# Norm tiles and gate/up steps moved across two stage borders of a one-layer language-model tower, with front work placed elsewhere

## What was changed

The first three norm slots (`EARLY`) are done inside attention slots 35 to 37, and the remaining ones follow. The exponentials' two buffers change places, so that the last group isn't in the tiles that the early norm slots write. The first three steps of cell 0 (`AHEAD`) are done inside norm slots 16 to 18, and the loop of cell 0 begins with step 3. The casts of the first two weight tiles, which stood ahead of the norm slots on GpSimd, now stand in slots 5 and 7. In the front, GpSimd fills `vx` ahead of the gathers and no longer behind them; the third bf16 part of two projections is made by VectorE and no longer by GpSimd; the columns of `Ms` are put in order by the product that makes them (three products of 128 columns for one of 384), so that one masked copy stands for three; one set of stack loads is issued by ScalarE; and the output bias is loaded and split in attention slots 18 to 21 on VectorE and no longer in the front on ScalarE and VectorE.

```diff
-            return hres[:, 9, S:2 * S] if n == 0 else hres[:, 4, 0:S]
+            return hres[:, 9, S:2 * S] if n == 0 else flat[:, 0:S]
...
+        EARLY = 3
         def tiles(slot, lag):
-            for s in range(NT + lag):
+            for s in range(EARLY, NT + lag):
                 slot(s, s, 0)
+        def early_tile(u):
+            return u - (NU + EARLY) if NU + EARLY <= u < NU + 2 * EARLY else None
...
-            return (exa, exb)[u // HG % 2][:, u % HG]
+            return (exb, exa)[u // HG % 2][:, u % HG]
...
+        AHEAD = 3
+        def first_k(r):
+            return AHEAD if r == 0 else 0
+        def ahead_k(s):
+            return s - NT if NT <= s < NT + AHEAD else None
...
@@ gpsimd
+            pool.memset(vc[:, :, E:E + 1], 1.0).then_inc(vx_ones, 1)
+            pool.memset(vc[:, :, E + 1:VC], 0.0).then_inc(vx_ones, 1)
             pool.wait_ge(ids_in, 16)
             gather(0, 9)
...
-            pool.wait_ge(Bs_in, 16 * TERMS)
-            pool.memset(vc[:, :, E:E + 1], 1.0).then_inc(vx_ones, 1)
-            pool.memset(vc[:, :, E + 1:VC], 0.0).then_inc(vx_ones, 1)
             rstd1(2)
-            low_part(2)
-            low_part(3)
...
-            pool.wait_ge(pv_ps, NG)
-            for k in range(2):
-                cast(k, k, wgu[:, 0, k, :])
+            def tile_and_cast(s, r, i):
+                norm_slot(s, r, i)
+                if s == 5 or s == 7:
+                    if s == 5:
+                        pool.wait_ge(pv_ps, NG)
+                    cast((s - 5) // 2, (s - 5) // 2, wgu[:, 0, (s - 5) // 2, :])
...
@@ scalar
-            act.wait_ge(bo_in, 16)
-            act.activation(boparts[:, 0, :], bo[:, 0, :], ACT.Copy).then_inc(bohi_made, 1)
...
+            load_stack(act, 1, 0, 4, qk_in[0])
...
+            def rescale(s, a, k):
+                act.wait_ge(gate_ps, s * HALVES + 2 * k + 2)
+                act.activation(bank(0, 2), bank(0, 2), ACT.Copy, scale=cur[:, a, k:k + 1])\
+                    .then_inc(gate_scaled, 1)
+                act.wait_ge(up_ps, s * HALVES + 2 * k + 2)
+                act.activation(bank(2, 2), bank(2, 2), ACT.Copy, scale=cur[:, a, KD + k:KD + k + 1])\
+                    .then_inc(up_scaled, 1)
...
+            def head_and_tile(u):
+                head_slot(u)
+                if early_tile(u) is not None:
+                    norm_slot(early_tile(u), early_tile(u), 0)
+            heads(head_and_tile)
+            def tile_and_rescale(s, r, i):
+                norm_slot(s, r, i)
+                if ahead_k(s) is not None:
+                    if ahead_k(s) == 0:
+                        act.wait_ge(cur_set, 1)
+                    rescale(0, 0, ahead_k(s))
...
@@ vector
-                for x in range(3):
-                    c = slice(x * HD, (x + 1) * HD)
-                    i = dve.scalar_tensor_tensor(out=Ms[0:KS, c].rearrange("p (e h) -> p h e", h=H),
...
+                dve.scalar_tensor_tensor(out=Ms[0:KS, :], in0=Mpart[:, 1, :], scalar=rmask[0:KS, 1:2], in1=Mres,
+                                         op0=ALU.mult, op1=ALU.add).then_inc(Ms_step, 1)
...
             residue(3, 7)
+            low_part(2)
+            low_part(3)
             values(1, 3)
...
+                elif 18 <= u < 22:
+                    bo_parts(u - 18)
...
@@ tensor
-                i = pe.matmul(bank(7)[0:KS, 0:MC], Bc[:, k, :, :], wqkv[:, k, :], start=(k == 0), stop=(k == KD - 1))
+                for m in range(3):
+                    c = slice(m * HD, (m + 1) * HD)
+                    i = pe.matmul(bank(7)[0:KS, c].rearrange("p (e h) -> p h e", h=H), Bc[:, k, :, :], wqkv[:, k, c],
+                                  start=(k == 0 and m == 0), stop=(k == KD - 1), skip_group_check=True)
...
+            def head_and_tile(u):
+                head_slot(u)
+                if early_tile(u) is not None:
+                    if early_tile(u) == 0:
+                        pe.wait_ge(max_made, 2 * NU)
+                    elif early_tile(u) == 1:
+                        pe.wait_ge(wo_in, 16)
+                        pe.wait_ge(Bs_in, 16 * TERMS)
+                        pe.wait_ge(Bsb_in, 48)
+                    else:
+                        pe.wait_ge(ex_made, NU * TB)
+                    norm_slot(early_tile(u), early_tile(u), 0)
...
+            def tile_and_steps(s, r, i):
+                norm_slot(s, r, i)
+                if ahead_k(s) is not None:
+                    if ahead_k(s) == 0:
+                        pe.wait_ge(xlo_made, NT)
+                    steps(0, 0, 0, ahead_k(s), ahead_k(s) + 1)
+            def slot(s, r, i):
+                if r == 1:
+                    pe.wait_ge(xlo_made, NT * 2)
+                    pe.wait_ge(h_made, NT)
+                steps(s, r, i, first_k(r), KD)
```

More of the change, by code:

```diff
@@ L142, in lm_tower_kernel, with boparts @@
         brow = hres[0:1, NT - 11, 0:2 * MC].rearrange("p (j c) -> p j c", j=2)
[L143 to L148, removed]
+        bparts = hres[0:1, 2, :].bitcast(BF16)[:, 0:3 * MC].rearrange("p (j c) -> p j c", j=3)
+        bo = hres[0:1, 8, :]
+        bo01 = hres[0:1, 9, :].bitcast(BF16).rearrange("p (j c) -> p j c", j=2)
+        bo2 = hres[0:1, NT - 2, 0:D // 2].bitcast(BF16)
+        def boparts(j):
+            return bo2 if j == 2 else bo01[:, j, :]
+        Bres = hres[0:R, 4, :]
+        Bparts = hres[0:R, 8:10, :].rearrange("p a c -> p (a c)").bitcast(BF16)[:, 0:3 * D]\
             .rearrange("p (j c) -> p j c", j=3)
@@ L151, in lm_tower_kernel @@
         Mpart = hres[0:KS, 3, MC:2 * MC].bitcast(BF16).rearrange("p (j c) -> p j c", j=2)
-        ds_ld = hres[0:IT, NT - 14, :]
+        ds_ld = flat[0:IT, 7 * D:8 * D]
         qkd = nc.dram_tensor("qkd", (NB, 2, 3, P, S), BF16, kind="Internal").ap()
@@ L218, in lm_tower_kernel @@
         boparts_made = sem("boparts_made")
-        bohi_made = sem("bohi_made")
-        bores_made = sem("bores_made")
+        bo_step = sem("bo_step")
         Bc_made = sem("Bc_made")
@@ L383, in _ @@
             sp.dma_start(brow[:, 0, 0:3 * HD], qkv_b).then_inc(bias_in, 16)
+            sp.wait_ge(wqkv_in, 16)
             sp.dma_start(hres[:, NT - 1, D // 2:D // 2 + 2 * IT * KD].rearrange("p (b c) -> p b c", b=NBLK),
@@ L386, in _ @@
             sp.dma_start(ds_ld, dn_s).then_inc(sall_in, 16)
-            sp.dma_start(bo[:, 0, :], wo_b.partition_broadcast(1)).then_inc(bo_in, 16)
             sp.wait_ge(chain, 4)
@@ L398, in _ @@
             sp.dma_start(woT, wo_T).then_inc(wo_in, 16)
-            sp.wait_ge(boparts_made, 1)
-            for j in range(3):
-                sp.dma_start(Bs[KS + j:KS + j + 1, :], boparts[:, j, :]).then_inc(Bsb_in, 16)
             def store_parts(i):
-                if i < 2:
+                if i < 4:
                     sp.wait_ge(part30_made, i + 1)
                 else:
-                    sp.wait_ge(part3_made, i - 1)
+                    sp.wait_ge(part3_made, i - 3)
                 sp.dma_start(qkd[i // 2, i % 2].rearrange("j p s -> p j s"), part[:, i % 2, :, :])\
@@ L412, in _ @@
             store_parts(1)
-            for i in range(2):
-                load_stack(sp, i, 0, 4, qk_in[0])
+            load_stack(sp, 0, 0, 4, qk_in[0])
             for i in range(2):
@@ L425, in _ @@
                     load_stack(sp, i, 0, H, qk_in[b])
+            sp.dma_start(bo, wo_b.partition_broadcast(1)).then_inc(bo_in, 16)
+            sp.wait_ge(boparts_made, 1)
+            for j in range(3):
+                sp.dma_start(Bs[KS + j:KS + j + 1, :], boparts(j)).then_inc(Bsb_in, 16)
             def load(n, odd, src):
@@ L495, in low_part @@
                                    ALU.subtract).then_inc(part3_made, 1)
+            vc = vx.rearrange("p t b h c -> p (t b h) c")
+            pool.memset(vc[:, :, E:E + 1], 1.0).then_inc(vx_ones, 1)
+            pool.memset(vc[:, :, E + 1:VC], 0.0).then_inc(vx_ones, 1)
             pool.wait_ge(ids_in, 16)
@@ L502, in _ @@
             gather(13, NT)
-            pool.wait_ge(Bs_in, 16 * TERMS)
-            vc = vx.rearrange("p t b h c -> p (t b h) c")
-            pool.memset(vc[:, :, E:E + 1], 1.0).then_inc(vx_ones, 1)
-            pool.memset(vc[:, :, E + 1:VC], 0.0).then_inc(vx_ones, 1)
             rstd1(2)
-            low_part(2)
-            low_part(3)
             def head_slot(u):
@@ L519, in head_slot @@
                     pool.tensor_tensor(np_[:, 1, :], m, np_[:, 0, :], ALU.subtract).then_inc(nparts_made, 1)
-                if u == 0:
+                if u == 1:
                     rstd1(3)
@@ L525, in head_slot @@
                         low_part(2 * b + m)
-            heads(head_slot)
             def cast(n, odd, dst):
@@ L588, in norm_slot @@
                                        ALU.add, ALU.mult).then_inc(xs_made, 1)
-            pool.wait_ge(pv_ps, NG)
-            for k in range(2):
-                cast(k, k, wgu[:, 0, k, :])
[L593 to L596, removed]
+            def head_and_tile(u):
```

(73 more changed lines are left out.)

## What the kernel has to compute

```python
h = einsum('bsr,dr->bsd', A.T[x], B) * 2                     # 2048 tokens, rank 16
y = layernorm(h)
qk = (y @ Wqk_w.T + Wqk_b).reshape(b, n, H, E, 2)
v  = (y @ Wv_w.T + Wv_b).reshape(b, n, H, E)
attn = softmax(einsum('bhqd,bhkd->bhqk', q, k)) / sqrt(128)
h = h + (attn @ v) @ Wo_w.T + Wo_b
y = layernorm(h)
gate = silu(y @ dequant(gate_q, gate_s).T)                   # one scale per 128 inputs
h = h + (gate * (y @ dequant(up_q, up_s).T)) @ dequant(down_q, down_s).T
```

## Where the time went without the edit

| | |
|---|---|
| time, median of 3 runs | 1430.14 us (1427.73 to 1431.78) |
| profiled execution, its own time | 1428.58 us |
| its span | 1426.8 us |
| busy in the span | TensorE 1390.5 us, VectorE 978.8, ScalarE 1080.8, GpSimd 379.7 |
| TensorE busy, 160 to 170 us and 170 to 180 us | 8.58 and 7.38 us of 10, granted clock 1.00 and 0.83 |
| TensorE busy, 225 to 230 us and 230 to 235 us | 2.20 and 3.58 us of 5, granted clock 0.87 and 0.50 |
| TensorE busy, 250 to 255 us | 4.43 us of 5, granted clock 1.00 |
| ScalarE rescale of gate or up (L711, L714) | 1088 ns each |
| three masked copies into `Ms` (L834) | 1.91 us |
| GpSimd fill of the value tile `vx` (L506) | 1.76 us, from 30.02 us on |
| GpSimd cast of one weight tile (L533) | about 1.0 us |

### Its profile

How to read it: one execution, slowest core, us unless ns; L and a number is a source line. 1 busy time by engine, 2 the same in 40 slices (tenths; PEclk the granted TensorE clock), 3 DMA queues, 4 the chain that set the end, 5 groups by cost and what they waited for, 6 DMA issues and landing times.

```text
span 1426.8 us, 20821 instructions
## 1 busy us (share of the span) xinstructions
PE 1390.5 (97%) x6679; PEld 634.0 (44%) x6679; DVE 978.8 (69%) x1465; ACT 1080.8 (76%) x1177; POOL 379.7 (27%) x487
## 2 busy tenths in 40 slices
PE   7899898999999999999999999999999999999997
PEld 5323253344444444444444444444444444444445
DVE  7887484466667676667666666766676677667667
ACT  2688566877877877787787778777877877787782
POOL 6211153221222122122212212221222122122217
PEclk7999998999999999999999999999999999999999
DMA  4820043101110110111011101101110111111236
GB/s 128 191 60 1 0 163 133 45 16 44 45 44 29 44 44 23 35 44 44 29 44 44 32 27 44 44 29 44 44 38 21 44 44 34 40 44 48 115 119 236
DMA packets 30163, 82.03 MB, mean 57 GB/s; under 512 B 5538, under 2 KB 9955, under 8 KB 29552
## 3 DMA queue, kind: packets, MB, share of 16 engines
q1 hardware_dynamic: 29616, 81.45, 17.7%
q0 software_dynamic: 512, 0.13, 0.1%
HBM read 61.37 MB, written 19.92 MB: 57 GB/s over the span
## 4 chain that ended last, share of the span: by engine, by line
PE 93%; DVE 3%; ACT 2%; issue 1%; POOL 1%; DMA 0%; DVEq 0%; ACTq 0%; POOLq 0%
PE banks L1406 27%; PE banks L1407 27%; PE banks L1393 27%; PE banks L1235 2%; PE banks L1275 2%; PE banks L1336 2%; PE banks L1222 2%; PE banks L1349 1%; ACT banks L714 1%; PE banks L1259 1%; PE banks L1374 1%; PE banks L1334 1%; PE banks L1179 1%; DVE hres L1062 1%; DVE nmax L990 0%
## 5 line engine op out<-in xcount | busy, mean ns | idle before, releaser
L1062 DVE SCALAR_TENSOR_TENSOR hres<-banks,cur,hres 128x512 f32<-128x512 f32 x864 | 630.1, 749 | 315.7 <-PE banks L1393 315.0
L1406 PE MATMUL banks<-xT,wreg 128*128 128x512 f16 x1792 | 681.2, 380 | 3.6 <-ACT banks L714 1.8
L1407 PE MATMUL banks<-xT,wreg 128*128 128x512 f16 x1792 | 680.9, 380 | 0.0
L711 ACT ACTIVATE banks<-banks,cur 128x1024 f32<-128x1024 f32 x392 | 426.5, 1088 | 159.2 <-PE banks L1407 159.2
L1393 PE MATMUL banks<-zT,wreg 128*128 128x512 f16 x1792 | 532.8, 379 | 0.0
L714 ACT ACTIVATE banks<-banks,cur 128x1024 f32<-128x1024 f32 x392 | 426.6, 1088 | 80.8 <-PE banks L1407 79.8
L1406 PEld LDWEIGHTS banks<-xT,wreg 128*128 128x128 f16 x1792 | 175.3, 98 | 228.9 <-DVE sums L1078 10.1
L1407 PEld LDWEIGHTS banks<-xT,wreg 128*128 128x128 f16 x1792 | 175.7, 98 | 205.5 <-issue 1.8
L1393 PEld LDWEIGHTS banks<-zT,wreg 128*128 128x128 f16 x1792 | 175.3, 98 | 206.3
L548 POOL CAST zT<-sums 128x512 f16<-128x512 f32 x112 | 68.6, 612 | 721.4 <-DVE sums L1078 721.4
L550 POOL TENSOR_TENSOR zT<-sums,zT 128x512 f16<-128x512 f32 x112 | 129.7, 1158 | 9.0
(11 more groups left out here) (157 smaller groups left out, 613.6 us busy)
## 6 DMA issues: line engine op xcount, KB each, us to landing
qst<-gu_q SPq DMA_DIRECT2D x56, 512.0 KB, 3.3
qst<-dn_q SPq DMA_DIRECT2D x28, 512.0 KB, 4.4
hkeep<-hres SPq DMA_DIRECT2D x16, 512.0 KB, 2.7
xT<-hkeep SPq DMA_DIRECT2D x8, 512.0 KB, 7.3
out<-xT SPq DMA_DIRECT2D x16, 256.0 KB, 3.0
qkd<-hres SPq DMA_DIRECT2D x8, 384.0 KB, 3.2
wreg<-hkeep SPq DMA_DIRECT2D x5, 512.0 KB, 8.0
out<-wreg SPq DMA_DIRECT2D x10, 256.0 KB, 2.1
```

The costliest lines, as they stand in the source:

```text
L711: act.activation(bank(0, 2), bank(0, 2), ACT.Copy, scale=cur[:, a, k:k + 1])\
L1062: dve.scalar_tensor_tensor(out=av, in0=ps, scalar=sc, in1=av, op0=ALU.mult, op1=ALU.add)\
L1406: pe.matmul(bank(2 * m + h), w, xT[:, 2 * p + h, k, 0, :], start=(k == 0), stop=False, skip_group_check=k > 0)
L1407: pe.matmul(bank(2 * m + h), w, xT[:, 2 * p + h, k, 1, :], start=False, stop=True, skip_group_check=k > 0)\
```

## Forecast, written ahead of the run

TensorE was taken to wait at both stage borders for a chain over other engines, its clock falling. Gains of 6.5 + 2.5 + 1.5 = 10.5 us off 1430.1 gave a forecast of 1419.8 us, range 1414.5 to 1425.0.

## Timing with the edit

Change in run time: -0.4%.

The changed kernel took 1423.04 us (median of 5 runs, 1422.82 to 1424.07); the kernel before, timed beside it on the same chip, 1428.82 us (5 runs). The ratio is 0.996, with a 95% interval of 0.9949 to 0.9972, so the change gives 5.8 us. The span of the profiled execution fell from 1426.8 to 1421.0 us.

The account below looks back on a forecast made before the run.

Parts of the forecast that it names:

- Steps ahead: Norm to feed-forward border: three steps in slots 16 to 18 put step 3's rescaling near 236.2, not 242.9; gives 6.5 us.
- The count of ScalarE's work: Norm to feed-forward border: six rescales, six transposed copies and one tile copy from about 225 on, some 11 us.
- Early norm slots: Attention to norm border: slots 0 to 2 beside the last value products bring tile 2 to 178.2; gives 2.5 us.
- The front: Kernel start: stack copy 2.3 us and masked copies about 1.3 us saved, gathers delayed about 1.3 us; 1.5 us taken.
- The delay of the gathers: Front: filling the value tile ahead of the gathers delays them by about 1.3 us.
- The bias split: Head units: the bias parts move there, with no separate cost charged; included when the front is taken as 1.5 us.
- The way to a slower end: Both borders: copy stop and ScalarE's load leave TensorE at 1.2 GHz some 20 us each; near 1436 us; slower 0.02.
- The casts of the weight tiles: Norm slots: the two casts fit GpSimd's slack.

## Afterwards

### Why the prediction was right about the way and too high about the size

The change was forecast to give 10.5 us, to 1419.8 us; it gave 5.8 us, 1423.04 us against 1428.82 us on the same chip. The time lies in the stated range of 1414.5 to 1425.0 us. The forecast counted from 1430.1 us, 1.3 us above the kernel before as timed here. Of the terms of the sum one was right in kind and too small, one had the wrong sign, one was mostly lost again, and one cost was missing.

**The main cause of the gain** is the three gate and up steps in the draining norm slots. From the transposes of tile 13 to cell 0's tanh the kernel took 27.17 us before and 19.51 us after, 7.7 us less. With the steps ahead taken out alone, the changed kernel took 1430.8 us, 0.57% (8.1 us) more, and the stretch 26.30 us.

**Steps ahead, forecast 6.5 us, measured 7.7 us.** The mechanism was right: ScalarE has the rescales to do in any case, and before it did them with an idle stretch ahead. The count of ScalarE's work was some 11 us from about the transposes of tile 13 to the rescaling of step 3; it took 10.8 us (226.85 to 237.68), where it had taken 18.3 us before (224.44 to 242.74). TensorE also kept 2.4 GHz, where before it ran the first steps of cell 0 at a granted clock of 0.50 after only 2.20 us of work in 5. The clock stayed up there in all six traces with steps ahead and fell in both without. How the 7.7 us divide between the idle time and the clock no run shows; the two traces without steps ahead differ by 0.87 us in the stretch, at a granted clock of 0.61 and 0.82 from 235 to 240 us.

**Early norm slots, forecast a gain of 2.5 us, measured a loss of 1.3 us.** This step failed. The forecast had seen the stop: ScalarE copies the last head group behind the statistics and the copy of tile 1, and TensorE waited 3.03 us for it. Counted from the last row maximum, tile 2's output product still came 1.3 us earlier than before (20.23 against 21.52 us), half of what was forecast. The sum did not charge what follows the stop; the forecast named it only as a way to end slower. The granted clock went from 1.00 to 0.50, and from tile 2's to tile 3's product it took 5.73 us (180.73 to 186.46) instead of 3.15 us (180.89 to 184.04). With that one copy moved ahead of the third early slot, the wait was gone, the clock stayed at 1.00, and the stretch from the last row maximum to tile 3's product fell from 25.96 to 20.22 us; the kernel took 0.9939 of the kernel before. With no early slots at all that stretch took 22.97 us. So the idea is worth about 2.8 us and its order cost 5.7 us, each read from one trace of each kernel. The loss of 1.3 us is partly luck: the kernel before had no stop above 1.2 us there and still ran at 1.2 GHz from about 174 to 177.5 us, while the kernel with no early slots, in the same order, did not. Against that one the early slots cost 3.0 us. The Trainium skill, in "TensorE: Matmul & The Clock Gate", Part 1, says that the clock gate opens with activity and falls back to 1.2 GHz after idleness, and that the moment varies from run to run; the traces agree: five kernels with the same stop took 24.35 to 25.96 us for the stretch, by how long the clock stayed low (it fell in all five, and in neither of the two changed kernels that had no such stop).

**The front, forecast 1.5 us, measured 0.3 us.** The parts that the forecast lists add up to 2.3 us, and why it took 1.5 it does not work out. Its parts are as forecast or better: the stack copy beside GpSimd's fill took 2.64 us and now takes 0.32 us (the two such copies of the kernel before with no fill beside them took 0.32 us too), the three masked copies of 1.91 us are one of 0.61 us. The delay of the gathers was forecast at 1.3 us; the first one starts 0.7 us later (4.08 against 3.35 us), and the first transposes of gathered rows start even earlier (12.03 against 12.64 us). The first row maximum comes 3.47 us earlier (2.2 to 3.5 us in the six traces with this front). But by unit 1 only 0.67 us is left, and by unit 5 0.28 us. Two things were not in the forecast. ScalarE, which now issues a set of loads, stood 5.49 us with the copy of the second token stack behind them, and 3.37 us when it did not issue them; with these loads issued by SyncE again, the first scores started at 34.52 us and not at 36.08 us, and unit 5 came 2.1 us earlier, in one trace, so this is likely and not settled. And TensorE ran at a granted clock of 0.50 from 36 to 48 us, where before it had 1.00 from 40 to 44 us. What holds the clock down there is open: filling the thin stretch from 28 to 32 us with idle products did not lift it. In six kernels with this front, unit 5 came anywhere from 1.1 us before to 1.1 us after the one trace of the kernel before, so by these rows this front gives about nothing on the whole.

On the stack copy, the Trainium skill, "GPSIMD Engine Reference", section 1, lists SBUF interfaces shared with VectorE, contended by VectorE instructions in a two-port mode or with two SBUF inputs. The copy's 2.64 us beside the fill and 0.32 us without it agree.

On the loads, the Trainium skill, "DMA: Bandwidth & Descriptors", section "Issuing engines are not separate DMA queues", says that issuing from several engines saves only the sequencer's time to initiate. The traces agree: with three loads on ScalarE the first scores started no earlier (36.08 to 37.54 us in six traces, 34.52 us with all on SyncE). They show the other side of it too: the issuing engine first had to wait for the store that the loads read, and stood there 5.49 us instead of 3.37 us.

**The bias split, forecast at no cost, measured 1.4 us.** The forecast only said that it lies in the head units. VectorE has 0.81 us to spare in a unit of 3.26 us there, and TensorE waits for its row maxima. Two of the four pieces take 1.20 us. The delay from unit 5 to unit 31 was 1.41 us or a little more in all six kernels that had them in units 18 to 21, and 0.00 us in the one that had them in unit 32. The time of that kernel (0.9972 of before, against 0.9960 of the changed kernel) doesn't show the gain.

**The way to a slower end** that was named, a low clock of some 20 us at each border, came true in part at one: 6.8 us of low clock at the attention border (179.1 to 186.0 us), and none at the other.

**The casts of the weight tiles** in norm slots 5 and 7 were forecast to fit. From tile 3 to tile 13 the norm stage took 40.40 us before and 40.39 us after.

The difference of 0.55 us behind the first tanh is not explained by the change, and its cause is open. Four kernels that are alike in that stretch took 1176.4 us for it and three 1174.7 us; the 1.7 us between them are one fall of the clock behind a stop of 2.4 us near 1390 us, which came in four of the seven traces (granted clock 0.66 from 1385 to 1390 us in one, where the changed kernel had 1.00 behind the same stop).

### What to carry to other kernels

Where a stage drains through other engines, give TensorE the first steps of the next stage there: they fill the idle time, and the low clock that came behind it stays away. When work is pulled ahead of a border, look on each engine's own queue for what now stands behind it; a wait of 3 us on TensorE cost 5.7 us, since the clock fell after it. Small side work fits a loop only if each piece is shorter than the slack of one turn (0.67 us goes into 0.81 us, 1.20 us does not), and a saving in a front is worth only what is left of it some units later.

### What was unexpected of the hardware

- After a stop of 3.03 us, two fp32 products of 512 columns took 1.92 us instead of 1.02, and the granted clock stayed at 0.50 for 6.8 us. In the kernel before, stops of at most 1.2 us were followed by a granted clock of 0.50 from about 174 to 177.5 us, and in another kernel the same stops by none.
- Behind the same stop of 2.4 us near the end, the clock fell in four of seven kernels that are alike there, which is 1.7 us of the kernel's time.
- TensorE can be busy all the time and stay at 1.2 GHz: in the changed kernel it was busy 4.00 of 4 us in the windows at 40 and at 44 us, with a granted clock of 0.50 in both.
- The same front code reached unit 5 with 2.2 us between the earliest and the latest of five traces.
